# Score products in two column halves, their sum by the turning product, and the back scale on ScalarE

### What does this kernel compute?

```python
# x: (4, 1024, 1024) f32; ctx: (4, 64, 1024); tok: (1024, 4); router: (64, 1024)
q = layernorm(x) @ W_q.T + b_q
scores = (q @ router.T) / sqrt(1024)                  # 64 scores for each token
scores = where(set number is one of the token's 4, scores, -inf)
vals, idx = top_k(scores, 2)                          # softmax over these two
x = x + tanh(g_xattn) * (softmax(vals)-weighted sum of ctx[b, idx])
h = layernorm(x)                                      # then per token, per block of 128 features:
amax = clip(max(abs(h_block)), 1e-4)
hd = float8_e4m3(h_block * (448 / amax)) * (amax / 448)
wd = the same for the weight, per 128x128 block
x = x + tanh(g_ffn) * bfloat16(hd @ wd.T)
```

### What does the change do?

The score products trade their operands: `fold` (64 columns) becomes the stationary matrix and the 128 turned tokens move, and even and odd blocks go to the two halves of the PSUM partitions (0 to 63, 64 to 127). The result has the scores in rows, as two partial sums. ScalarE copies it to SBUF (`scores_rows`), and one product with the copy as the stationary matrix and `pair` (two 64x64 identities above each other) as the moving one turns it back and adds the halves (`sum_scores`). The write of `down` goes from VectorE to ScalarE (`scale_down`), and the orders of work of PE, ACT and DVE within a slot change. The declarations of two semaphores for the copy and one for `down` are left out below.

```diff
--- before.py
+++ after.py
@@ -142,6 +142,7 @@
         mv1 = sb("mv1", [P, R2, 2], F32)
         ve1 = sb("ve1", [P, R2], F32)
         rstd1 = sb("rstd1", [P, R2], F32)
+        sct = sb("sct", [2 * N, R2, P], F32)
         masked = sb("masked", [P, R2, N], F32)
         top8 = sb("top8", [P, R2, 8], F32)
         picked = sb("picked", [P, R2, 2, D], F32)
@@ -175,7 +176,8 @@
         w_banks = [psFk, psVk]
         psS = psum("psS", [P, HALF], F32)
         psT = psum("psT", [P, HALF], F32)
-        ps_sc = [bank[:, 0:N] for bank in (psS, psT)]
+        ps_sct = psS[:, 0:P]
+        ps_sc = psT[:, 0:N]
         ps_bq = psS[:, 2 * P:2 * P + N]
 
 
@@ -460,6 +465,7 @@
             def dequantise(t):
 
                 r = t.place % R2
+                pool.wait_ge(down_done, count(t))
                 pool.wait_ge(q_done, count(t))
                 pool.tensor_tensor(blocks(xv[:, r, :]), blocks(qb[:, r, :]), wide(down[:, r, :]), ALU.mult).then_inc(xd_done, 1)
 
@@ -555,10 +561,17 @@
             def x_cols(t):
 
                 r = t.place % R2
-                wait_past(act, sc_ready, t.plus(-R2))
+                wait_past(act, sct_ready, t.plus(-R2))
                 for h in range(NH):
                     act.wait_ge(xt_ready, count(t, NH, h))
                     act.activation(xt[:, r, h * KH:(h + 1) * KH, :], psX[h][:], ACT.Copy).then_inc(xt_copied, 1)
+
+            def scores_rows(t):
+
+                r = t.place % R2
+                act.wait_ge(sct_ready, count(t))
+                wait_past(act, sc_ready, t.plus(-R2))
+                act.activation(sct[:, r, :], ps_sct, ACT.Copy).then_inc(sct_copied, 1)
 
             def exp_second(t):
 
@@ -586,10 +599,17 @@
                 act.activation(squared[:], xve[:, r, :], ACT.Square, scale=float(D) ** -0.5,
                                accum_out=sumsq[:, r:r + 1]).then_inc(sq_done, 1)
 
+            def scale_down(t):
+
+                r = t.place % R2
+                act.wait_ge(amax_done, count(t))
+                wait_past(act, xd_done, t.plus(-R2))
+                act.activation(down[:, r, :], amax[:, r, :], ACT.Copy, scale=1.0 / FP8_MAX).then_inc(down_done, 1)
+
             def scale_tile(t):
 
                 r = t.place % R2
-                act.wait_ge(scales_done, count(t, 2))
+                act.wait_ge(scales_done, count(t))
                 scale_up(xv[:, r, :], up[:, r, :], xv[:, r, :], v_done)
 
             def magnitude(t):
@@ -658,10 +678,12 @@
             fold_cols()
             x_cols(first(0))
             w_high(0)
+            scores_rows(first(0))
             x_cols(first(1))
             w_scale_up(4)
             exp_second(first(0))
             w_scale_up(5)
+            scores_rows(first(1))
             w_scale_up(6)
             w_dequantise(3)
             w_high(1)
@@ -672,6 +694,7 @@
             w_high(3)
             w_dequantise(5)
             exp_second(first(1))
+            scale_down(first(0))
             scale_tile(first(0))
             magnitude(first(0))
             w_high(4)
@@ -679,38 +702,45 @@
             w_high(5)
             x_cols(first(3))
             centre(first(1))
+            scores_rows(first(2))
             squares(first(1))
             w_dequantise(7)
             w_high(6)
             high(first(0))
             exp_second(first(2))
+            scale_down(first(1))
             scale_tile(first(1))
             magnitude(first(1))
             w_high(7)
+            scores_rows(first(3))
 
             def slot(k, live):
                 if live(2) and first_slot(k):
                     x_cols(k.plus(2))
                 if live(0):
                     centre(k)
+                if live(1):
+                    exp_second(k.plus(1))
                 if live(0):
                     squares(k)
+                if live(-2) and not first_slot(k):
+                    layer_half(k.plus(-2), 0)
                 if live(2) and not first_slot(k):
                     x_cols(k.plus(2))
-                if live(1):
-                    exp_second(k.plus(1))
-                if live(-2):
+                if live(-2) and first_slot(k):
                     layer_half(k.plus(-2), 0)
-                if live(-1) and first_slot(k):
+                if live(0):
+                    scale_down(k)
+                if live(2):
+                    scores_rows(k.plus(2))
+                if live(-1):
                     high(k.plus(-1))
                 if live(0):
                     scale_tile(k)
+                if live(-2):
+                    layer_half(k.plus(-2), 1)
                 if live(0):
                     magnitude(k)
-                if live(-1) and not first_slot(k):
-                    high(k.plus(-1))
-                if live(-2):
-                    layer_half(k.plus(-2), 1)
 
             slots(act, slot)
 
@@ -821,11 +851,18 @@
                 if t.static() and t.number() == 0:
                     pe.wait_ge(fold_done, 1)
                     pe.wait_ge(bias_done, 1)
-                wait_past(pe, masked_done, t.plus(-R2))
+                wait_past(pe, sct_copied, t.plus(-1))
                 for f in range(KB):
-                    mm = pe.matmul(ps_sc[t.place % R2], xt[:, t.place % R2, f, :], fold[:, f, :],
-                                   start=(f == 0), stop=(f == KB - 1))
-                mm.then_inc(sc_ready, 1)
+                    odd = f % 2
+                    mm = pe.matmul(ps_sct[odd * N:(odd + 1) * N, :], fold[:, f, :], xt[:, t.place % R2, f, :],
+                                   start=(f < 2), stop=(f >= KB - 2))
+                mm.then_inc(sct_ready, 1)
+
+            def sum_scores(t):
+
+                pe.wait_ge(sct_copied, count(t))
+                wait_past(pe, masked_done, t.plus(-1))
+                pe.matmul(ps_sc, sct[:, t.place % R2, :], pair[:], start=True, stop=True).then_inc(sc_ready, 1)
 
             def turn_tile(t):
 
@@ -875,15 +912,18 @@
             spread_maxima(2)
             scores(first(0))
             turn_x(first(1))
+            sum_scores(first(0))
             w_turn(1)
             scores(first(1))
             turn_x(first(2))
+            sum_scores(first(1))
             w_turn(2)
             w_turn(3)
             w_turn(4)
             w_turn(5)
             turn_x(first(3))
             scores(first(2))
+            sum_scores(first(2))
             w_turn(6)
             turn_tile(first(0))
             scores(first(3))
@@ -892,6 +932,8 @@
             def slot(k, live):
                 if live(-2):
                     layer(k.plus(-2), 0, 0, STEPS)
+                if first_slot(k):
+                    sum_scores(k.plus(1))
                 if live(2):
                     turn_x(k.plus(2))
                 if live(-2):
@@ -902,8 +944,12 @@
                     layer(k.plus(-2), 1, 12, 20)
                 if live(-1):
                     turn_tile(k.plus(-1))
+                if live(-2) and not first_slot(k):
+                    layer(k.plus(-2), 1, 8, 12)
+                if live(2):
+                    sum_scores(k.plus(2))
                 if live(-2):
-                    layer(k.plus(-2), 1, 20 if first_slot(k) else 8, STEPS)
+                    layer(k.plus(-2), 1, 20 if first_slot(k) else 12, STEPS)
 
             slots(pe, slot)
 
@@ -1010,7 +1056,7 @@
                 r = t.place % R2
                 dve.wait_ge(sc_ready, count(t))
                 dve.wait_ge(rstd1_done, count(t))
-                dve.scalar_tensor_tensor(out=masked[:, r, :], in0=ps_sc[r], scalar=rstd1[:, r:r + 1],
+                dve.scalar_tensor_tensor(out=masked[:, r, :], in0=ps_sc, scalar=rstd1[:, r:r + 1],
                                          in1=bias[:, bass.ds(t.group, 1), :].rearrange("p a n -> p (a n)"),
                                          op0=ALU.mult, op1=ALU.add).then_inc(masked_done, 1)
                 dve.drain()
@@ -1063,12 +1109,13 @@
                 r = t.place % R2
                 dve.wait_ge(acmax_done, count(t))
                 dve.wait_ge(rstd2_done, count(t))
+                wait_past(dve, down_done, t.plus(-R2))
                 dve.tensor_scalar(amax[:, r, :], acmax[:, r, :], rstd2[:, r:r + 1], AMAX_EPS, ALU.mult,
                                   ALU.max).then_inc(amax_done, 1)
                 dve.wait_ge(amax_done, count(t))
                 dve.reciprocal(ainv[:, r, :], amax[:, r, :]).then_inc(ainv_done, 1)
-                dve.tensor_scalar(down[:, r, :], amax[:, r, :], 1.0 / FP8_MAX, None, ALU.mult).then_inc(scales_done, 1)
                 dve.wait_ge(ainv_done, count(t))
+                wait_past(dve, v_done, t.plus(-R2))
                 dve.tensor_scalar(up[:, r, :], ainv[:, r, :], FP8_MAX, rstd2[:, r:r + 1], ALU.mult,
                                   ALU.mult).then_inc(scales_done, 1)
 
@@ -1178,20 +1225,20 @@
                     low(k.plus(-2))
                 if live(0):
                     add_set(k, 1)
+                if live(-1) and first_slot(k):
```

(14 more changed lines are left out.)

### What does the profiler show before the change?

One profiled execution on the slowest core, in us unless ns is written; L12 is line 12 of the kernel. 1 busy time (PEld: TensorE's weight loads), 2 busy tenths in 40 slices (PEclk: granted clock), 3 DMA queues, 4 the chain that ended last, 5 costly groups with the idle time before them and its releaser, 6 DMA issues.

```text
span 537.9 us, 8589 instructions
## 1 busy us (share of the span) xinstructions
PE 486.3 (90%) x2708; PEld 294.1 (55%) x2708; DVE 475.8 (88%) x841; ACT 337.2 (63%) x727; POOL 214.8 (40%) x199
## 2 busy tenths in 40 slices
PE   1976329779999999999999999999999999999897
PEld 1456328445566655566666666666666666664443
DVE  5698998899999999999999999999999999988641
ACT  1747759366666666666666766666666666665631
POOL 7687763453333333333333333333333333333110
PEclk9977557998999999999999999999999999999999
DMA  8922123345444445445443544444445544333011
GB/s 298 409 96 79 39 78 119 119 155 157 156 156 152 142 142 161 143 136 156 152 152 146 155 146 150 137 156 156 156 131 153 153 152 153 117 119 118 39 40 78
DMA packets 21973, 76.00 MB, mean 141 GB/s; under 512 B 3324, under 2 KB 3332, under 8 KB 21956
## 3 DMA queue, kind: packets, MB, share of 16 engines
q0 software_dynamic: 9216, 33.56, 22.1%
q1 hardware_dynamic: 11600, 41.95, 21.0%
q10 hardware_dynamic: 1140, 0.28, 0.3%
HBM read 59.00 MB, written 16.78 MB: 141 GB/s over the span
## 4 chain that ended last, share of the span: by engine, by line
PE 77%; DVE 11%; issue 4%; ACT 3%; POOL 2%; DVEq 1%; DMA 1%; SPq 0%; POOLq 0%
PE psF L854 55%; PE psX L725 10%; PE psS L826 5%; PE psT L826 4%; DMA w_rows<-in_L_ffn_weight 1%; DVE ec L961 1%; PE psF L784 1%; ACT xve L531 1%; DVE w_amax L923 1%; DVE wt L975 1%; POOL picked L449 1%; DVEq L1016 1%; DVE st L1001 1%; POOL xve L464 1%; DVE acmax L1058 1%
## 5 line engine op out<-in xcount | busy, mean ns | idle before, releaser
L854 PE MATMUL psF<-wt,late 128*128 128x512 f16 x1536 | 343.3, 380 | 0.3 <-ACT late L608 0.3
L854 PEld LDWEIGHTS psF<-wt,late 128*128 128x128 f16 x1536 | 150.5, 98 | 169.5 <-issue 1.9
L531 ACT ACTIVATE xve<-xve,up 128x128 f32<-128x128 f32 x256 | 78.3, 389 | 13.0 <-DVE up L1072 10.7
L464 POOL TENSOR_TENSOR xve<-qb,down 128x1024 f32<-128x1024 bf16 x32 | 60.5, 1891 | 64.6 <-DVE qb L1089 64.6
L616 ACT ACTIVATE ob<-psF,pow 128x512 bf16<-128x512 f32 x64 | 44.0, 687 | 64.6 <-PE psF L854 64.6
L561 ACT ACTIVATE xt<-psX 128x512 f32<-128x512 f32 x64 | 35.0, 595 | 72.2 <-PE psX L725 72.2
L436 POOL TENSOR_TENSOR rstd<-ve,neg_half 128x1 f32<-128x1 f32 x32 | 20.5, 639 | 147.6 <-DVE idx L1019 146.9
L449 POOL DMA_INDIRECT picked<-in_ctx,idx x64 | 63.7, 995 | 22.3 <-issue 14.9
L1098 DVE TENSOR_TENSOR late<-psX,late 128x512 f16<-128x512 f32 x64 | 40.7, 678 | 11.5 <-ACT late L608 11.5
L1070 DVE TENSOR_SCALAR down<-amax 128x8 f32<-128x8 f32 x32 | 48.3, 1510 | 0.0
L578 ACT ACTIVATE xve<-late,sum 128x1024 f32<-128x1024 f32 x32 | 36.7, 1147 | 14.0 <-DVE late L1045 13.5
(11 more groups left out here) (94 smaller groups left out, 567.5 us busy)
## 6 DMA issues: line engine op xcount, KB each, us to landing
xs<-in_x SPq DMA_DIRECT2D x32, 512.0 KB, 3.3
out_x<-late SPq DMA_DIRECT2D x31, 512.0 KB, 5.7
w_rows<-in_L_ffn_weight SPq DMA_DIRECT2D x8, 512.0 KB, 11.8
late<-in_L_xattn_W_q SPq DMA_DIRECT2D x4, 1024.0 KB, 13.1
picked<-in_ctx,idx POOLq DMA_INDIRECT x64, 4.9
out_x<-late SPq DMA_DIRECT2D x2, 256.0 KB, 2.0
r_rows<-in_L_xattn_desc_router ACTq DMA_DIRECT2D x1, 256.0 KB, 7.0
tok_i<-in_itok_Sx ACTq DMA_DIRECT2D x1, 16.0 KB, 4.1
```

The lines of the kernel that those rows point to most:

```text
L464: pool.tensor_tensor(blocks(xv[:, r, :]), blocks(qb[:, r, :]), wide(down[:, r, :]), ALU.mult).then_inc(xd_done, 1)
L531: ins = act.activation(dst[:, fs], src[:, fs], ACT.Copy, scale=cols[:, f:f + 1])
L854: mm = pe.matmul(psF[h][:], part[:, r, k, :], wt[:, w, k, h * HALF:(h + 1) * HALF], start=(i == 0), stop=(i == STEPS - 1))
```

### How long did it take before?

| | |
|---|---|
| Median of 3 runs | 539.61 us (539.21 to 540.99) |
| The profiled execution | 540.03 us, span 537.9 us |
| PE busy | 486.3 us (90%), 2708 instructions |
| PE weight loads busy | 294.1 us (55%) |
| DVE busy | 475.8 us (88%), 841 instructions |
| ACT busy | 337.2 us (63%) |
| POOL busy | 214.8 us (40%) |
| Chain that ended last | PE 77%, DVE 11%, issue 4%, ACT 3%, POOL 2% |

### What was expected?

TensorE was taken to bound the steady slots. Scores falling from 1.73 to 0.95 us, less 0.22 for the sum, save 0.56 us in about 27 slots, 15 us in all, giving 524.5 us, range 518 to 534.

### Did it help?

The edit cost 0.75% of the run time.

The changed kernel takes 544.14 us (median of 5 runs, 543.69 to 545.43) against 540.19 us for the kernel before, run beside it: a ratio of 1.0075, 95% interval 1.0054 to 1.0096. It is slower by about 4 us where 15 us less was forecast.

The account below looks back on a forecast made before the run.

Parts of the forecast that it names:

- a TensorE slot shorter by 0.56 us in 27 slots: TensorE's steady slots of about 13.8 us: 1.73 - 0.95 - 0.22 = 0.56 us less each, about 15 us in all.
- VectorE's slack: VectorE in steady slots: losing the write of down, 1.5 us a tile, leaves room for the shorter slot.
- The scores' size: Score products on TensorE: eight pairs fall from 1.73 to 0.95 us, and the summing product adds 0.22 us.
- The named way to a slower kernel: TensorE's scores: half loads don't overlap, 1.73 us stay, the sum adds 0.22 in 27 slots; 545.5 us; slower had chance 0.07.
- The hop over ScalarE: Copy of the scores on ScalarE: hides behind the tile's turn and four products, 0.88 + 0.86 us; ScalarE has room.

### Why was the prediction wrong?

The prediction said 524.5 us, from a TensorE slot shorter by 0.56 us in 27 slots; measured were 544.14 us, against 540.19 before.

**The step that failed: VectorE's slack.** It was written that VectorE loses the write of `down`, 1.5 us a tile, and so has room for the shorter slot; the new order of VectorE's work, also part of the change, got no term. VectorE gained no such room, because the time of `down` was a wait that the next small write took over, and in the new order its list even got longer: this is the main cause of the outcome. The 1.70 us of `down` were a wait for GpSimd's 1.89 us multiplication of the tile with the back scale: `down` ended 0.02 us behind it, while `up`, of the same form, took 0.22 us, and `down` itself 0.12 us in the first tiles of the kernel before, where it did not meet the multiplication. In the changed kernel the new order put the softmax's `prob` in that place, and it took 2.03 us instead of 0.29, again ending 0.02 us behind the multiplication. With the multiplication cut to half the features, `prob` fell by 0.86 us, exactly as much as the multiplication, and the kernel took 524.0 us. With only the softmax's three writes moved ahead of the rounding, the kernel took 527.6 us. With VectorE's order as before, and `down` still on ScalarE, it took 532.83 us; the kernel before took 539.93 us beside these three. In a kernel with the new scores and VectorE's order as before, taking `down` off VectorE was worth 0.05 us a slot (532.83 against 533.22 us).

**Why slower, and not just without gain.** VectorE's list for a slot took 13.53 us before, under TensorE's 13.85. In the changed kernel it takes 13.95, and with a gap at the loop's turn in every fourth slot 14.05 in the mean of the 26 slots, so it bounds. Some 0.34 us of the 0.42 come from a later start of the multiplication, 0.42 us behind the rounding's end (316.01 - 315.59) instead of 0.08 (312.20 - 312.12); `prob` waits for that too. About 0.27 of them are a second collision: GpSimd's small power of `sumsq` now meets the rounding and takes 1.45 us instead of 0.56. With the halved multiplication the power missed the rounding in some slots, and there the gap was 0.14 us instead of 0.41 and `prob` shorter by 0.26. With the softmax ahead of the rounding the power took 0.56 us again, and the gap was 0.14 us. The other 0.06 us or so go with GpSimd's new wait for ScalarE's write of `down`: the gap was 0.14 or 0.15 us where that wait is and 0.08 or 0.09 where it is not. The rest, about 0.1 us, fits `amax` standing directly behind the maxima that it needs (1.24 us from start to start, where the rounding before took 1.13); that is not shown, as it was not tried by itself.

**The scores' size was nearly right.** The prediction took 0.95 us for the eight products and 0.22 for the sum. Measured are 1.02 and 0.17. It left out what the neighbours lose: the eight weight products ahead of the scores took 1.82 us from start to start instead of 1.73, and the turn behind them 0.93 instead of 0.88. The change of the array's layout is the likely reason, but it was not tried by itself. The saving is 0.40 us a slot and not 0.56, and TensorE's slot free of waits is 13.45 us. Where nothing but TensorE bounds the loop, its 26 slots take 349.7 us instead of 361.7; 2.1 of these 12.0 us come from the first slot alone (15.58 us before), which the prediction did not foresee and whose cause is open.

**The named way to a slower kernel did not happen.** It was that the loads of 64 columns stay in the way and 1.73 us remain. The 16 instructions took 1.02 us, 0.064 each and not 0.108. The time near 545 us came by another way.

**The hop over ScalarE is free**, as forecast, apart from the 0.17 us of the sum itself: with the hop in place and the softmax's writes moved ahead of the rounding, TensorE had no wait in the loop.

The Trainium skill has this collision as a rule (SBUF — State Buffer, section "Who interferes with whom"): VectorE and GpSimd share one pair of SBUF ports, `tensor_scalar` can enter a mode that takes it, and the loser is blocked for the other's whole instruction, while a `tensor_reduce` never contends. The traces agree: `down`, `prob`, `up` and `amax`, all `tensor_scalar`, each ended 0.02 to 0.04 us behind the multiplication in the kernel where it met it, and the maxima took 1.21 us beside it where the softmax came first. By the same section an operation of VectorE with two inputs in SBUF contends with one of GpSimd that reads SBUF. The 1.45 us of the power beside the rounding agree with that, with VectorE the one that holds on.

### What carries over to other kernels?

A small operation with a long row is a question, not a cost: compare it with its twin of the same shape (here 1.70 us against 0.22), and look for what ends at the same moment on GpSimd. Moving such an operation to another engine moves the wait to the next one of its kind; what helps is to fill the stretch beside GpSimd's work with operations that don't collide, such as a reduction. An unchanged instruction list in a new order also counts as a change of its own. And when the bounding engine gets shorter by 0.4 us, first add up the others from start to start: VectorE stood only 0.32 us below, so no more than that could have come without it. With the gap at the loop's turn it was less: with VectorE's work all as before, the new scores brought 25 slots to 13.67 us in the mean, from 13.845.

### What had not been expected of the hardware

- The wait can take an operation of two numbers for each of 128 partitions: `prob` took 0.29 or 2.03 us by its place alone. A reciprocal of 128x8 took 0.20 us inside the multiplication, where a `tensor_scalar` of the same size took 1.65 to 1.79.
- It works in both directions: GpSimd's power of one number per partition took 0.56 us, or 1.45 beside VectorE's rounding.
- By the records `prob` starts 0.12 us ahead of the multiplication (315.89 and 316.01) and still ends behind it, so the recorded starts don't tell which of the two gets its way.
- Score products with 64 stationary columns in two column halves cost 1.02 us for eight (128 moving columns, float32), against 1.73 with 128 stationary columns and 64 moving, and their neighbours, which use the array in another layout, lose 0.09 and 0.05 us.
